# The tokens' chain behind attention, run as two halves of two tiles instead of one group of four

**Profiler page.** How to read it: one execution, slowest core, us unless ns; L and a number is a source line. 1 busy time by engine, 2 the same in 40 slices (tenths; PEclk the granted TensorE clock), 3 DMA queues, 4 the chain that set the end, 5 groups by cost and what they waited for, 6 DMA issues and landing times. The chain is left out here.

```text
span 2590.4 us, 31542 instructions
## 1 busy us (share of the span) xinstructions
PE 2494.1 (96%) x11384; PEld 1860.7 (72%) x11384; DVE 1265.3 (49%) x2323; ACT 712.7 (28%) x1089; POOL 775.7 (30%) x766
## 2 busy tenths in 40 slices
PE   7999999999899998999997999999999999999997
PEld 5454545555454544778787789999999899999987
DVE  2134445354554454465553454455544555445454
ACT  0121111122111212222122334343433434334332
POOL 1200111203021111102013444455534555345343
PEclk9999999999999998999998999999999999999999
DMA  4101001020201011133244555555555555545553
GB/s 163 44 17 49 33 17 65 1 81 1 82 17 65 1 65 66 65 114 98 81 164 133 171 185 165 170 176 187 182 157 170 189 185 190 157 160 184 156 173 109
DMA packets 133933, 290.56 MB, mean 112 GB/s; under 512 B 25062, under 2 KB 25062, under 8 KB 131808
## 3 DMA queue, kind: packets, MB, share of 16 engines
q1 hardware_dynamic: 89536, 181.91, 21.3%
q0 software_dynamic: 44320, 107.64, 13.0%
HBM read 233.54 MB, written 77.10 MB: 120 GB/s over the span
## 5 line engine op out<-in xcount | busy, mean ns | idle before, releaser
L61 PE MATMUL ps_exp<-xeT_hi,ew_hi 128*128 x1472 | 496.2, 337 | 0.0
L63 PE MATMUL ps_exp<-xeT_hi,ew_lo 128*128 x1472 | 485.9, 330 | 0.0
L62 PE MATMUL ps_exp<-xeT_lo,ew_hi 128*128 x1472 | 485.3, 330 | 0.0
L1363 POOL DMA_INDIRECT out<-yo,slots x160 | 219.8, 1374 | 276.6 <-DVE yo L1514 241.3
L63 PEld LDWEIGHTS ps_exp<-xeT_hi,ew_lo 128*128 128x128 f32 x1472 | 277.1, 188 | 10.2
L62 PEld LDWEIGHTS ps_exp<-xeT_lo,ew_hi 128*128 128x128 f32 x1472 | 277.7, 189 | 9.1
L61 PEld LDWEIGHTS ps_exp<-xeT_hi,ew_hi 128*128 128x128 f32 x1472 | 277.6, 189 | 8.8
L267 POOL TENSOR_SCALAR veps<-mv 128x4 f32<-128x4 f32 x32 | 15.1, 471 | 863.4 <-DVE mv L280 863.4
L1497 DVE TENSOR_TENSOR gate_e<-ps_exp,sil_e 128x320 f32<-128x320 f32 (+3 forms) x184 | 99.3, 540 | 327.5 <-ACT sil_e L1463 327.5
L850 PE MATMUL ps_att<-V,probsT 128*128 128x512 f32 x544 | 254.1, 610 | 4.5 <-ACT probsT L941 4.1
L831 PE MATMUL ps_att<-xnT,QM 128*128 128x512 f32 (+3 forms) x640 | 244.4, 531 | 0.0
(11 more groups left out here) (192 smaller groups left out, 3639.8 us busy)
## 6 DMA issues: line engine op xcount, KB each, us to landing
w_raw<-in_L_ffn_w SPq DMA_DIRECT2D x98, 1024.0 KB, 5.2
XN<-in_x SPq DMA_DIRECT2D x8, 1024.0 KB, 5.4
T<-in_x SPq DMA_DIRECT2D x8, 1024.0 KB, 5.1
x<-A SPq DMA_DIRECT2D x8, 1024.0 KB, 4.2
xn<-H SPq DMA_DIRECT2D x8, 1024.0 KB, 4.3
xn2T<-T SPq DMA_DIRECT2D x8, 1024.0 KB, 4.6
xT<-xn2T SPq DMA_DIRECT2D x8, 1024.0 KB, 10.3
x1t<-x SPq DMA_DIRECT2D x8, 1024.0 KB, 6.2
```

The lines of the kernel that those rows point to most:

```text
L61: pe.matmul(out, lhsT[0], rhs[0], start=start, stop=False)
L62: pe.matmul(out, lhsT[0], rhs[1], start=False, stop=False)
L63: return pe.matmul(out, lhsT[1], rhs[0], start=False, stop=stop)
L1363: pool.indirect_dma_start(out=out, out_offset=bass.IndirectOffsetOnAxis(ap=slots[:, e, t, 0:1], axis=0), in_=yo[:, t, :], in_offset=None, ...
```

**Starting point.**

- median of 3 runs: 2588.52 us (2586.75 to 2593.53)
- profiled execution, its own time: 2592.08 us
- its span in the profile: 2590.4 us
- TensorE matmul, busy: 2494.1 us (96%)
- TensorE weight load, busy: 1860.7 us (72%)
- VectorE, busy: 1265.3 us (49%)
- GpSimd, busy: 775.7 us (30%)
- ScalarE, busy: 712.7 us (28%)
- mean granted TensorE clock: 0.984 of full

**Computes.**

```python
def xattn(x, context):                        # x: (2, 2048, 512), context: (2, 128, 512)
    a = attention(x, x, x, causal=True) + x
    h = layer_norm(a)
    c = attention(h, context, context) + h
    h = layer_norm(c)
    f = relu(h @ W1 + b1)
    return relu(layer_norm(f + h))

def ffn(x):                                   # 32 experts, 4 per token, 4 of 8 groups of experts
    w, idx = top4_of_top_groups(softmax(x @ wg.T))
    dest = slot_of(idx)                       # running count of each expert's tokens, at most 640
    xe = x[tokens_of_slots]
    y = scatter_add(((silu(xe @ w1) * (xe @ w3)) @ w2) * weight_of_slot)
    return y + silu(x @ sw1) * (x @ sw3) @ sw2

x = x + xattn(layernorm(x), context)
x = x + ffn(layernorm(x))
```

**Change tried.** Each group's chain becomes two chains of two tiles each (h = 0 and 1), each with its own PSUM bank, half of T, DMAs and semaphores; the router's steps (`lmax` to `slots`) stay one chain for the group, numbered h = 2. Steps that worked on two column blocks of four tiles now work on the four blocks of one tile, and c0, c1, f0, f1, g0 and g1 on one tile instead of two. A half starts when its two tiles are attended and the same half of the group before has its logits, with no wait for the rest of that group's chain, apart from the transposes into a bank that the router still reads. `token_places` now simulates TensorE, VectorE and ScalarE with a clock that moves on by what the steps themselves take, and lays out the chain that is ready first.

```diff
@@ -30,9 +30,7 @@
 MASKED = -3.0e38
 SCALE = float(D) ** -0.5
 EPS_X, EPS_H = 1e-5, 1e-3
-DVE_LAG = 0.5
-DVE_SHARE = 0.9
-HOP = 1.0
+HOP = 0.8
 SCATTER_EVERY = 3.0
 KB = 1024
-TOKEN_STEPS = [
-    ("stats1", "dve", 2.8), ("norm1a", "dve", 2.6), ("norm1b", "dve", 2.6), ("turn1a", "pe", 0), ("turn1b", "pe", 0),
-    ("cscore", "pe", 0), ("cmax", "dve", 1.0), ("cturn", "pe", 0), ("cprod0", "pe", 0), ("c0", "dve", 1.4),
-    ("cprod1", "pe", 0), ("c1", "dve", 1.4), ("stats2", "dve", 2.8), ("norm2a", "dve", 2.6), ("norm2b", "dve", 2.6),
-    ("turn2a", "pe", 0), ("turn2b", "pe", 0), ("f0", "pe", 0), ("g0", "dve", 2.6), ("f1", "pe", 0),
...
+HALF_STEPS = [
+    ("stats1", "dve", 1.7, 1.6), ("norm1a", "dve", 1.5, 0), ("norm1b", "dve", 1.5, 0), ("turn1a", "pe", 0.45, 0.7),
+    ("turn1b", "pe", 0.45, 0.7), ("cscore", "pe", 1.8, 0), ("cmax", "dve", 0.6, 0.8), ("cturn", "pe", 0.25, 0.5),
+    ("cprod0", "pe", 0.86, 0), ("c0", "dve", 1.0, 0), ("cprod1", "pe", 0.86, 0), ("c1", "dve", 0.85, 0),
+    ("stats2", "dve", 1.7, 1.6), ("norm2a", "dve", 1.5, 0), ("norm2b", "dve", 1.5, 0), ("turn2a", "pe", 0.45, 0.7),
+    ("turn2b", "pe", 0.45, 0.7), ("f0", "pe", 3.43, 0), ("g0", "dve", 1.5, 0), ("f1", "pe", 3.43, 0),
+    ("g1", "dve", 1.5, 0), ("stats3", "dve", 1.7, 1.6), ("norm3a", "dve", 1.5, 0), ("norm3b", "dve", 1.5, 0),
+    ("x1", "dve", 1.6, 0), ("stats4", "dve", 1.7, 1.6), ("xn", "dve", 0.8, 0), ("turn3a", "pe", 0.45, 0.7),
+    ("turn3b", "pe", 0.45, 0.7), ("logits", "pe", 1.8, 0)]
+GROUP_STEPS = [
+    ("lmax", "dve", 0.5, 1.2), ("groups", "dve", 2.5, 0), ("keep", "dve", 2.0, 0), ("choose", "dve", 2.5, 0),
+    ("hot", "dve", 2.5, 0), ("rank", "pe", 0.5, 0), ("place", "dve", 3.0, 0), ("reach", "dve", 1.5, 0),
+    ("slots", "dve", 2.5, 0)]
...
+class Clock:
+    def __init__(self, order):
+        self.order, self.starts, now = order, [], 0.0
+        for step in order:
+            self.starts.append(now)
+            now += self.pe_time(*step)
+        self.starts.append(now)
+        self.shift, self.p = 0.0, {"pe": 0, "dve": 0}
+        self.dve, self.dve_done, self.act, self.act_done = 0.0, 0, 0.0, 0
...
+    def take(self, who, least, at, cost, behind):
+        p = max(self.p[who], least, self.running(at))
+        if who == "pe":
+            if self.end(p - 1) >= at and p - 1 >= max(self.p[who], least):
+                p -= 1
+            done = max(at, self.end(p)) + cost
+            self.shift += cost
+        else:
+            before = max(self.p[who], least, p - 1)
+            if p < len(self.order) and not (self.dve_time(*self.order[p]) and at + cost / 2 > self.end(p)):
+                p = before
+            self.dve_through(p)
+            done = self.dve = max(at, self.dve) + cost
+        self.p[who] = p
+        if behind:
+            self.act_through(p if who == "dve" else p - 1)
+            done = max(done + HOP / 2, self.act) + behind
+        return p, done
...
+    attended = {}
+    for p, (kind, a, *j) in enumerate(order):
         if kind == "p":
-            done_at[a // GT] = now
-    start.append(now)
+            attended[a] = p
     places = [[] for _ in order]
-    free, by_pe, p = 0.0, False, 0
-    for s in range(B * G):
-        at = max(free, done_at[s] + HOP)
-        for name, who, cost in TOKEN_STEPS:
-            if who == "pe":
-                at += HOP
-                p = max(p, int(np.searchsorted(start, at)) - 1)
-                if p < len(order):
-                    at = max(at, start[p + 1])
-            else:
-                if by_pe:
-                    at += HOP
-                p = max(p, int(np.searchsorted(start, at, side="right")) - 2)
-                if p + 1 < len(order) and takes_dve(order[p + 1]) and at + cost / 2 > start[p + 2]:
-                    p, at = p + 1, start[p + 2] + DVE_LAG
-            by_pe = who == "pe"
-            while p >= len(places):
-                places.append([])
-            places[p].append((name, s))
-            at += cost * DVE_SHARE if who != "pe" else 0.0
-        free = at
-        for i in range(SCATTER_STEPS):
-            q = max(p, int(np.searchsorted(start, at + i * SCATTER_EVERY, side="right")) - 1)
-            while q >= len(places):
-                places.append([])
-            places[q].append((f"scatter{i}", s))
+    def put(p, token):
+        while p >= len(places):
+            places.append([])
+        places[p].append(token)
+    done = {}
+    chains = {(g, h): [HALF_STEPS if h < 2 else GROUP_STEPS, 0, 0.0, 0] for g in range(B * G) for h in range(3)}
+    def ready(g, h):
+        steps, i, at, place = chains[g, h]
+        name = steps[i][0]
+        needs = []
+        if i == 0 and h < 2:
+            p = attended[g * GT + 2 * h + 1]
+            at, place = clock.end(p) + HOP + 1.0, max(place, p)
+            if g:
+                needs.append(("logits", g - 1, h))
+        if i == 0 and h == 2:
+            needs += [("logits", g, 0), ("logits", g, 1)]
+            if g:
+                needs.append(("slots", g - 1, 2))
+        if name == "turn1a" and g:
+            needs.append(("lmax", g - 1, 2))
+            if h == 1:
+                needs.append(("place", g - 1, 2))
+        if name == "hot" and g:
+            needs.append((f"scatter{SCATTER_STEPS - 1}", g - 1, 2))
+        if any(n not in done for n in needs):
+            return None
+        for n in needs:
+            at, place = max(at, done[n][1]), max(place, done[n][0])
+        return at, place
+    while chains:
+        able = [(found, key) for key in chains for found in [ready(*key)] if found]
+        (at, place), (g, h) = min(able, key=lambda f: (f[0][0], f[1]))
+        steps, i, *_ = chains[g, h]
+        name, who, cost, behind = steps[i]
+        crosses = i == 0 or steps[i - 1][1] != who or steps[i - 1][3]
+        p, end = clock.take(who, place, at + HOP * bool(crosses), cost, behind)
+        put(p, (name, g, h))
+        done[name, g, h] = p, end
+        chains[g, h] = [steps, i + 1, end, p]
+        if i + 1 == len(steps):
+            del chains[g, h]
+            if h == 2:
+                for n in range(SCATTER_STEPS):
+                    q = max(p, clock.running(end + n * SCATTER_EVERY))
+                    put(q, (f"scatter{n}", g, h))
+                    done[f"scatter{n}", g, h] = q, end + n * SCATTER_EVERY + 2.0
...
@@ -625,14 +715,14 @@
         XN, xnT, V, QM, probs, probsT = (k[n] for n in ("XN", "xnT", "V", "QM", "probs", "probsT"))
         A, H, T = k["A"], k["H"], k["T"]
-        Tx = T[:]
+        Tx = [T[:, h].rearrange("p c n -> p (c n)").rearrange("p (t d) -> p t d", d=D) for h in range(2)]
...
+        half_names = ("var_ready rstd_ready h_ready turned T_copied cscored cmax_ready cexped cturned cp_copied c_made "
+                      "c_copied f_made f_copied x1_ready xn2_ready x1_stored xn_stored xnT_stored x_again").split()
...
-                for name, g in tokens:
+                for name, g, h in tokens:
+                    tiles = slice(2 * h, 2 * h + 2)
                     if name == "f1":
-                        sp.wait_ge(s["f_made"], 2 * g + 2)
-                        sp.dma_start(Tx, x_v[g]).then_inc(s["x_again"], 16)
+                        sp.wait_ge(s["f_made"][h], 2 * g + 2)
+                        sp.dma_start(Tx[h], x_v[g][:, tiles, :]).then_inc(s["x_again"][h], 16)
                     if name == "x1":
-                        sp.wait_ge(s["x1_ready"], g + 1)
-                        sp.dma_start(x1_v[g], A[g % 3][:]).then_inc(s["x1_stored"], 16)
+                        sp.wait_ge(s["x1_ready"][h], g + 1)
+                        sp.dma_start(x1_v[g][:, tiles, :], A[g % 3][:, tiles, :]).then_inc(s["x1_stored"][h], 16)
                     if name == "xn":
-                        sp.wait_ge(s["xn2_ready"], g + 1)
-                        sp.dma_start(xn_v[g], H[:]).then_inc(s["xn_stored"], 16)
+                        sp.wait_ge(s["xn2_ready"][h], g + 1)
+                        sp.dma_start(xn_v[g][:, tiles, :], H[:, tiles, :]).then_inc(s["xn_stored"][h], 16)
                     if name == "turn3b":
-                        sp.wait_ge(s["T_copied"], 6 * g + 6)
-                        sp.dma_start(xnT_dram[g], T[:]).then_inc(s["xnT_stored"], 16)
+                        sp.wait_ge(s["T_copied"][h], 6 * g + 6)
+                        sp.dma_start(xnT_dram[g][:, :, h * (GN // 2):(h + 1) * (GN // 2)], T[:, h]
+                                     ).then_inc(s["xnT_stored"][h], 16)
...
-            def token(name, g):
+            def token(name, g, h):
+                bank = ps[:, TK + h % 2, :]
                 if name[:4] == "turn":
-                    n, half = int(name[4]) - 1, "ab".index(name[5])
-                    if half:
-                        pe.wait_ge(s["T_copied"], 6 * g + 2 * n + 1)
+                    n, i = int(name[4]) - 1, "ab".index(name[5])
+                    if i:
+                        pe.wait_ge(s["T_copied"][h], 6 * g + 2 * n + 1)
```

(177 more changed lines are left out.)

129 lines of the change are left out of this document (52 added, 77 removed), and 2 rows, old and new, of the table TOKEN_STEPS.

**Forecast.** TensorE was taken to bound the kernel, its matmuls filling 96% of the span. 17 us between shared and routed experts plus 12 in attention, less 5 for hops and commands, gave 24 us: 2564.5 us, between 2550 and 2580.

**Outcome.** The edit saved 1.7% of the run time.

The changed kernel takes 2546.74 us (median of 4 runs, 2542.66 to 2548.89); the kernel before took 2589.74 us beside it (4 runs, 2586.75 to 2593.53). The ratio is 0.9831, with a 95% interval of 0.9813 to 0.985: faster by 43 us. That is beyond the forecast range of 2550 to 2580 us, on the fast side.

What follows compares the result with a forecast made beforehand.

Steps and rivals of the forecast that it cites:

- the seam's wait: TensorE's largest single wait, 13.9 us between shared and routed experts; an earlier last scatter was to take off 13 us.
- The seam: Between shared and routed experts: last scatter 25 us earlier or more, saving 13 us of waiting and 4 us of clock.
- The 0.50 granted behind the wait: Clock granted in the stretch behind the wait between shared and routed experts; roughly 4 us more were said to go there.
- The waits for H: In attention, TensorE waits 17.4 us in nine pieces behind norms and xn; about half, 8 us, should go.
- The price of more hops: Nearly twice as many hops that in-order TensorE can trip over, and more small commands: 5 us lost.
- The clock: Clock TensorE loses with its waits: 4 us regained between shared and routed experts, some 4 us in attention.
- a stretch that was granted 0.83: Stretch of attention taken to have waits for H, 3.4 us lost in 20; basis for some 4 us of clock.
- The other side: Half a microsecond of waiting at each of 104 new TensorE steps, 52 us against 20 saved: about 2620 us; slower 0.06.

**Why the time fell by 43 us, and why 24 us were forecast.**

The forecast was 2564.5 us, between 2550 and 2580; measured were 2546.74 us, against 2589.74 us before. The direction was right, the size was not.

**The main cause.** The gain comes from two things together: a group's chain of small steps behind attention is cut into two half chains, and the halves' steps stand apart in TensorE's order, each where a closer placement clock (the model by which `token_places` lays out the list) expects its input to be ready. Two runs that stand between the kernel before and the changed kernel split it, in microseconds:

| | time | gain |
|---|---|---|
| whole groups of four (the kernel before, beside these runs) | 2588.45 | |
| both halves of a step in the whole group's place | 2575.52 | 12.9 |
| the changed kernel, with its last group alone held until the router before it is through | 2559.85 | 15.7 |
| the changed kernel | 2546.74 | 13.1 |

The three add up to 41.7 us, since the kernel before took 2588.45 us beside these runs and 2589.74 us beside the changed kernel. The first step is the halving by itself. The second is what the new places give in attention and in the shared expert, the early start of all groups but the last included, since both kernels have the same wait of 13.7 us at the seam between shared and routed experts. The third is the early start of the last group, which takes that wait off.

The early start is no gain by itself. A group's chain that starts when the group before has its logits, and not when its router is through, made the kernel slower with whole groups of four (2608.6 us) and with halves in step (2598.8 us): two chains want VectorE at once. With whole groups, TensorE's longest wait for the router's mask, 6.1 us, stood behind three layer-norm steps of the next group on VectorE, 8.0 us in sum. With the halves laid apart, each where its own work is ready, it paid: 2559.9 us, still with the old figures for a step's time. The placement clock that counts TensorE's own time for the tokens and VectorE's queue gave the rest, 2546.7 us. The steps of this second sum (13 us, then 23 us lost, then 39 us, then 13 us) depend on their order, and another order was not run. In the run that lays the halves apart they also have the shorter steps' own VectorE times and the first half its own start, and neither part was split off. Whole groups of four under the new placement clock were not run, so how much of the 15.7 and 13.1 us needs the halves stays open.

**Where it shows.** In the profiled executions the span fell by 43.2 us: 11.6 us at the seam (13.9 to 2.3), 17.4 us of waits for H (the normalised tokens, which VectorE writes and TensorE transposes), all of them, 5.3 us of waits for the shared expert's gate, less 4.6 us by which all other time without a matmul grew in sum, and 13.5 us of busy time of the same matmuls. The last goes with the clock, granted at 0.984 of full before and 0.991 after. The forecast had 13 us for the seam's wait, 8 us for H, 8 us for the clock and 5 us against them. So what it missed by, 19 us, is 9.4 us of waits for H, 5.3 of the gate and 5.5 of the clock, less 1.4 at the seam; against the 5 us stand 4.6.

**The seam, forecast at 17 us: right in mechanism, too large.** The forecast said that the last group's slots come too late, that they would come 25 us earlier or more, and that this takes the wait off, 13 us of it and 4 us of clock. The slots came 68.6 us earlier (1342.87 to 1274.30); 36.0 us of that are the last group's early start, since with that group held they came at 1310.27; the rest was won ahead of it. The held kernel had the wait of 13.7 us back and took 2559.85 us: the seam is worth 13.1 us, of which 11.4 are the wait. The 4 us of clock don't show: the matmuls' busy time was 2479.5 us with the wait and 2480.6 us without. The 0.50 granted behind the wait in the kernel before, from which the 4 us were read, was low for such a wait: with the same wait, the lowest stretch of 20 us was granted 0.70 in the held kernel and 0.66 in that with halves in the old places.

**The waits for H, forecast at 8 us: too small.** The step that failed was "about half of those waits". Half is what halves in the old places give (17.4 to 8.9 us, 2575.52 us). The new placement clock took the other half as well. It puts a step behind what it needs by what runs on TensorE and VectorE; with the halves laid apart by the old figures the waits for H were still 22.4 us, with the new placement clock none. I had named the closer model and given it nothing of its own. The waits for the shared expert's gate, 5.3 us, were overlooked, though they stood in the same list: four tiles' worth of VectorE work in a row ahead of a short step that TensorE needs. Halves in the old places kept them (6.3 us), halves laid apart had none.

**The price of more hops, forecast at 5 us: near in size by luck, wrong in cause.** A hop is a hand-over from one engine to another. TensorE has 104 more steps, and the time without a matmul, apart from the waits at the seam, for H and for the gate, grew by 4.6 us in sum, with 4.0 us in one wait behind the split of the shared expert's input on VectorE. But with the first half of each group held until all four tiles are attended, which leaves the number of steps as it is, the kernel took 2535.75 us and had 8 us less without a matmul than the changed kernel. Its time without a matmul, apart from the same three groups of waits, was 4.8 us less than before the change, not 4.6 us more. So hops as such cost little; where they stand costs.

**The clock, forecast at 8 us in all: too small, and read from a wrong stretch.** TensorE's busy time fell by 13.5 us. The forecast gave 4 us to attention by a stretch that was granted 0.83, taken for one with waits for H. Its wait, at 972.15, was for transposed probabilities, 3.47 us. A wait for H of 4.0 us stands in this one, and its clock was lower still (the columns are the stretch in us, its length, the busy time of TensorE, its weight loads, VectorE, ScalarE and GpSimd, then the clock, DMA share and GB/s):

```profile
1020.00:1040.00 20.00, 15.38 (x57) 9.77 (x58) 4.52 (x8) 3.58 (x5) 10.47 (x11) 0.74 0.02 1
```

An estimate by stage, from stretches of 20 us, busy time times the share of the clock that was missing: in attention from 200 to 1040 us, 14.3 us before and 7.4 after; from 1040 to 1400 us, with the shared expert and the seam, 7.3 and 3.0; elsewhere nearly the same. The Trainium skill, in "TensorE: Matmul & The Clock Gate", section "What's actually happening", says that a gate lets through all or half of the array's clock pulses by how busy the array has been. By that rule fewer idle stretches give faster matmuls; the trace agrees between the kernel before and the changed one, with the same 11384 matmuls at 2494.1 us before and 2480.6 us after. Between the other runs the busy time does not follow the idle time, as the last section shows.

**The other side.** Half a microsecond of waiting at each new step, 2620 us, did not happen. Yet one part of it was near: the early start with the old figures, with the halves in step, gave 2598.77 us. The chance of a slower kernel hung on the places, and the profile before has no row that shows what a new layout will do.

**What to carry to other kernels.**

Where an in-order engine threads a side chain through its main list, cut the chain into pieces that are out of step with one another, so that no long run on VectorE stands ahead of a short step that TensorE needs. Place the steps by a clock that counts the chain's own time on every engine, and try more than one start: here the start of the first half alone moved the time by 11 us, and starting as early as the data allowed was not the best. Before a step is moved earlier, ask what two chains will do to the engine they share.

**What the runs showed of the hardware that was not expected.**

The clock that is lost does not follow the sum of the waits. With halves apart and old figures TensorE had no matmul for 82.3 us of the span, its matmuls took 2476.1 us, and the mean granted clock was 0.994. The changed kernel had 66.6 us without one, took 2480.6 us and was granted 0.991. With the halves in step it was 98.4 us, 2498.6 us and 0.984. The longest wait behind the first load was 4.3, 4.0 and 6.4 us in the three. The kernel with the last group held had one of 13.7 us and 78.8 us in all, and yet 2479.5 us and 0.990, so neither the sum nor the longest wait orders them. These are single profiled executions, and the clock differs between executions too: over four executions of the changed kernel the mean was 0.991 to 0.993, and in the 20 us from 100 us on, which are placed alike in the changed kernel and the one with the last group held, it was 0.91 in the one and 1.00 in the other. Whether more than this tells the first two apart was not found.

A small load can stand behind large transfers. The load of the slot table, 160 KB, took 4.2 us to land in the kernel before and 11.3 us in the changed one. There SyncE issued it within 1.1 us of a load and a store of 1024 KB each:

```profile
1313.95 0.37 SPq L462 DMA_DIRECT2D x1t<-x  x1
1314.36 0.51 SPq L539 DMA_DIRECT2D out<-yt  x1
1315.05 0.37 SPq L294 DMA_DIRECT2D slots<-slot_table  x1
```

In the four kernels where it stood so it took 11.1 to 11.3 us, in the four where it came 10 us or more after that pair 4.2 to 4.4 us. SyncE had waited 31.1 us for the data of the store, with the load of the table behind it in its order. So the first gather came only 45.4 us earlier than before the change, though the slots came 68.6 us earlier. TensorE's wait at the seam was 2.3 us even so.

A store of 512 KB landed in 2.8 us where one of 1024 KB had taken 4.2 us, so the halves cost more transfer time in sum. The Trainium skill, "DMA: Bandwidth & Descriptors", section "Bandwidth", says that larger transfers come nearer the peak rate. It has this from loads issued by GpSimd; these two times, of stores issued by SyncE, agree.
